# Four chained graph networks on one core: source-only matrices of the sheaf pass made in the first pass and kept in DRAM, node products cut into quarters

## The chip, the core and the metric

One core of a Trainium2 chip runs the whole program: TensorE (PE; its weight loads are shown apart as PEld), VectorE (DVE), ScalarE (ACT), GpSimd (POOL) and SyncE (SP, which only issues DMAs here), with sixteen DMA engines beside them. The metric is the device time of one execution in microseconds, the median of three runs.

## What is computed

Four graph networks follow one another on 12,500 nodes with 16 features and 400,000 edges, which come sorted by destination. Each adds its output to `x` after a layer norm and a ReLU: a GCN with two layers, a GAT with two layers, a sheaf layer and a relational GCN with two layers.

```
h = maximum(layernorm(x), 0);  x = x + gcn(h);   x = x + gat(h')
h = maximum(layernorm(x), 0);  x = x + sheaf(h); x = x + rgcn(h')

sheaf(x):
  xs, xd = x[src], x[dst]
  reflection(a, b) = relu([a, b] @ W1.T + b1) @ W2.T + b2
  F_s, F_d = householder(reflection(xs, xd)), householder(reflection(xd, xs))
  L = -F_s.T F_d;   coef = deg[src]**-0.5 * deg[dst]**-0.5
  msg_s, msg_d = coef * (L xd), coef * (L.T xs)
  out = relu(x - zeros.at[src].add(msg_s) - zeros.at[dst].add(msg_d))
```

The sheaf layer is the only one that adds messages at the source too, and the sources are in no order. So equal sources can lie anywhere in a group of 128 edges.

## The kernel before

Edge number e lies on partition e // 3125, so one column of 128 edges holds one edge from each partition. 25 columns (`C`) make a chunk, 125 chunks (`NCH`) make a pass, and a loop body holds five chunks (`NB` buffers, `NIT` = 25 turns). There are seven passes over all edges: GCN1, GCN2, GAT1, GAT2, SHEAF, REL1, REL2. In each, POOL gathers one row per edge, one column by one indirect DMA (`fetch_columns`, L582; the row numbers stand in `idx_chunk`). In GCN1, SHEAF and the REL passes it gathers all 25 columns; in the others PE and DVE look some up instead.

In GCN1, DVE does for each chunk (`edge_chunk`) a one-hot of edge types, selectors for the later look-ups (`make_selectors`, from rows that PE spreads at L836), one-hots of a histogram of sources (`count_step`, L1068 from `weight_lohi`), then waits for the chunk's gathers and scans the rows along the edges (`scans`, L1281), and at last hands POOL the row numbers of the chunk five ahead (L1272). SP stores the selectors and the scanned rows.

The sheaf pass runs as a software pipeline: step n works on chunk n as `front` and on chunk n-1 as `back`. DVE's order in a step is `sheaf_front` (L1480 to L1494: wait for the gathers, scan the destination's rows into `pair`), `messages` (L1068 and L1523 to L1541, on tiles of 128x800), then the sums at the source. The 25 columns are split in two for these:

- The last 11 (`DIRECT`) are summed by PE into PSUM, as a product of two one-hots: `lo_hot` (the low seven bits of the source) is the weight, and `src_product` (`src_products`, L1553: where the high part equals the tile's number, the message, else 0; 128x1568 elements, two buffers) is the moving side, in four parts of 400, 400, 384 and 384 elements (`to_src`, L976). DVE waits for a buffer until PE has used the column two before.
- The first 14 (`ADDED`) are added to tables in DRAM by POOL, one accumulating indirect DMA per column (`add_and_fetch`, L598). Such a DMA may name a row only once. So for each column a 128x128 matrix says which edges share a source: PE spreads the sources (`src_wide`, L953), DVE compares (`equality`: `ends<-ps`, then `node_rows<-ends,below` and the reduce L1505), and PE sums repeated rows (`repeats_summed`, L963). All but the first of equal ones go to spare rows (`rows_of_added` writes `add_idx`).

PE's order in a step: transposes of the pair (L923), a two-layer network on it (L932, L942, with ACT's ReLU at L767 between), `repeats_summed` of the back chunk, then `src_wide` and the columns of `to_src` in turn. POOL's order is fixed: 14 adds of chunk c, 25 fetches of chunk c+3 (`AHEAD`), then a wait until the adds have landed. SP stores the scanned rows of each chunk.

Waits are on semaphores written out by hand; each engine runs its instructions in the order of the code. `then` has DVE wait for its own last instruction.

## Time and profile before

| what | us |
|---|---|
| median of 3 runs (lowest, highest) | 31955.49 (31933.75, 31970.48) |
| the profiled execution's own time | 31973.62 |
| its span, first to last instruction | 31971.8 |
| GCN1 pass, about | 200 to 4100 of the span |
| sheaf pass, about | 14840 to 23510 of the span |

Busy shares over the span: POOL 75%, DVE 55%, PE 53%, ACT 7%. The chain that ended last is 60% POOL and 18% "issue" (time in which an engine waited for nothing that the profile shows), of which the fetch line L582 alone has 47% and the adds L598 9%. All times below are microseconds, means of one instruction nanoseconds. A timeline row is: start, length, engine, line, operation, output<-input, shape, count, and in brackets the idle time before it with what ended it. Rows that read "xN" with N above 1 run from the first start to the last end.

### The profile page before, as it was taken

To read this page: it belongs to the slowest core of one execution; us is meant where nothing else is said; L and a number is where in the kernel's file an instruction comes from. 1 tells how busy PE (TensorE), PEld (TensorE's weight loads), DVE (VectorE), ACT (ScalarE), POOL (GpSimd) and SP (SyncE) were. 2 spreads that over 40 slices of the span, in tenths; PEclk is the share of its full clock that TensorE was granted. 3 is DMA by queue.
4 is the path that set the end of the run, shared out by engine and by line. 5 is a ranking of instruction groups with operands and counts; after the bars stand their busy time and mean duration, and the time that the engine had idled before them with its cause. 6 is when DMAs were issued, how large, how long until landed. Compare 5 with 4: busy or idle time off the path is not lost.

```text
span 31971.8 us, 264276 instructions
## 1 busy us (share of the span) xinstructions
PE 16963.3 (53%) x79768; PEld 10311.8 (32%) x80093; DVE 17616.7 (55%) x36540; ACT 2095.0 (7%) x2818; POOL 24103.6 (75%) x22686
## 2 busy tenths in 40 slices
PE   1111169995777588885888888888860000100000
PEld 1111134442333233333666666666640000100000
DVE  4444447765777488884777777777753333211111
ACT  0000000001212111110000000000000000000000
POOL 6777777776777577776888888888867777677777
PEclk9999999997999699996777777777865555555555
DMA  1111111111222122221111111111111111100001
GB/s 51 54 53 45 39 30 40 40 35 41 59 59 59 29 51 50 50 49 12 12 12 12 12 12 12 11 12 11 12 42 30 29 30 29 30 14 13 13 13 13
DMA packets 1257893, 973.55 MB, mean 30 GB/s; under 512 B 683702, under 2 KB 1118998, under 8 KB 1252886
## 3 DMA queue, kind: packets, MB, share of 16 engines
q0 software_dynamic: 921760, 249.04, 9.9%
q1 hardware_dynamic: 203286, 415.70, 3.5%
q10 hardware_dynamic: 132192, 300.84, 2.8%
q8 instruction: 318, 5.21, 0.1%
q14 instruction: 337, 2.76, 0.0%
HBM read 491.96 MB, written 472.03 MB: 30 GB/s over the span
## 4 chain that ended last, share of the span: by engine, by line
POOL 60%; issue 18%; PE 16%; DVE 5%; DMA 0%; DVEq 0%; POOLq 0%; ACT 0%; SPq 0%; ACTq 0%
POOL work L582 47%; PE ps L898 10%; POOL acc L598 9%; PE ps L895 4%; DVE hn L1378 3%; POOL ends L640 2%; PE ps L869 1%; POOL spread L609 1%; DVE wide_lanes L1427 1%; PE ps L862 1%; DVE ps L1068 0%; POOL node_rows L576 0%; DVE work L1345 0%; DVE ends L1068 0%; DVE work L1068 0%
## 5 line engine op out<-in xcount | busy, mean ns | idle before, releaser
L582 POOL DMA_INDIRECT work<-table,idx_chunk x13500 | 13942.5, 1033 | 4153.9 <-issue 4113.5
L582 POOL DMA_INDIRECT work<-rel_table,idx_chunk x6250 | 5897.3, 944 | 1992.1 <-issue 1992.1
L898 PE MATMUL ps<-scratch,ends 128*128 128x462 bf16 (+3 forms) x29675 | 6451.7, 356 | 19.3 <-issue 0.2
L906 PE MATMUL ps<-stage,onehot_p 128*128 128x112 f32 (+4 forms) x196 | 100.6, 617 | 7872.0 <-DVE stage L1068 7872.0
L976 PE MATMUL ps<-ends,node_rows 128*128 128x400 f32 (+1 forms) x11000 | 3935.1, 510 | 188.7 <-DVE ends L1553 188.7
L898 PEld LDWEIGHTS ps<-scratch,ends 128*128 128x128 bf16 x30000 | 2758.9, 99 | 3048.2 <-issue 264.5
L598 POOL DMA_INDIRECT acc<-add_rows,add_idx x1750 | 3104.5, 1774 | 558.6 <-issue 532.9
L1068 DVE TENSOR_TENSOR work<-work,ps 128x200 f32<-128x200 f32 (+3 forms) x625 | 292.1, 467 | 5799.2 <-DMA work<-rel_table,idx_chunk 5774.3
L895 PE MATMUL ps<-scratch,ends 98*128 98x462 bf16 (+3 forms) x10000 | 2638.5, 358 | 1487.6 <-DVE node_rows L1378 844.6
L1553 DVE SCALAR_TENSOR_TENSOR ends<-iota_row,scratch 128x1568 f32<-128x1568 f32 x1375 | 2523.7, 1850 | 697.3 <-PE ps L976 677.9
L976 PEld LDWEIGHTS ps<-ends,node_rows 128*128 128x128 f32 x11000 | 2105.0, 198 | 1708.1 <-DVE ends L1553 342.4
L906 PEld LDWEIGHTS ps<-stage,onehot_p 128*128 128x128 f32 x196 | 49.1, 311 | 7921.4 <-DVE stage L1068 7921.4
L1281 DVE TENSOR_TENSOR_SCAN work<-ps,work 128x25 f32<-128x25 f32 x8000 | 1329.7, 249 | 1816.8 <-DMA work<-table,idx_chunk 1808.0
L1378 DVE TENSOR_REDUCE hn<-ps 128x33 f32<-128x924 f32 x2000 | 1941.4, 997 | 499.2 <-PE ps L898 453.9
L1345 DVE TENSOR_REDUCE work<-ps 128x16 f32<-128x1568 f32 x1000 | 1790.8, 1793 | 729.7 <-PE ps L898 707.9
L842 PE MATMUL ps<-scratch 128*128 128x98 bf16 x3250 | 383.4, 279 | 3216.2 <-DVE scratch L1068 3216.2
L895 PEld LDWEIGHTS ps<-scratch,ends 98*128 98x128 bf16 x10000 | 817.1, 99 | 2825.0 <-DVE node_rows L1378 1124.0
L1378 DVE TENSOR_REDUCE node_rows<-ps 128x19 f32<-128x950 f32 x1250 | 1420.8, 1145 | 443.0 <-PE ps L898 391.9
L932 PE MATMUL ps<-node_rows,w_refl 128*128 128x128 f32 (+1 forms) x6250 | 1329.1, 378 | 97.8 <-ACT scratch L767 97.5
L842 PEld LDWEIGHTS ps<-scratch 128*128 128x128 bf16 x3250 | 244.5, 131 | 3351.4 <-DVE scratch L1068 3351.4
L932 PEld LDWEIGHTS ps<-node_rows,w_refl 128*128 128x128 f32 (+1 forms) x6250 | 1200.4, 280 | 275.5 <-ACT scratch L767 128.6
L942 PEld LDWEIGHTS ps<-w_refl,scratch 128*128 128x128 f32 x6250 | 1092.0, 259 | 47.8
(286 smaller groups left out, 18101.9 us busy)
## 6 DMA issues: line engine op xcount, KB each, us to landing
work<-table,idx_chunk POOLq DMA_INDIRECT x13500, 2.4
ends<-sel ACTq DMA_DIRECT2D x375, 512.0 KB
work<-rel_table,idx_chunk POOLq DMA_INDIRECT x6250, 2.3
running<-work SPq DMA_DIRECT2D x125, 675.0 KB, 3.3
running<-work SPq DMA_DIRECT2D x375, 200.0 KB, 1.9
sel<-scratch SPq DMA_DIRECT2D x125, 512.0 KB, 2.7
running<-work SPq DMA_DIRECT2D x125, 425.0 KB, 3.2
running<-work SPq DMA_DIRECT2D x125, 400.0 KB, 2.5
```

Of the source, the lines that this page charges most:

```text
L582: pool.indirect_dma_start(rows[:, c, :], None, gathered[k], bass.IndirectOffsetOnAxis(ap=idx_chunk[b][:, c:c + 1], axis=0)).then_inc((s_go ...
L598: pool.indirect_dma_start(acc_tables[c], bass.IndirectOffsetOnAxis(ap=add_idx[b][:, c:c + 1], axis=0), add_rows[b][:, c, :], None, compute ...
L640: pool.indirect_dma_start(nodes(ends, w)[:, t, :], None, running[k], bass.IndirectOffsetOnAxis(ap=end_idx[:, t:t + 1], axis=0)).then_inc(s ...
L895: nc.tensor.matmul(dst, hi_T, elsewhere[k][0:NT, o:o + w], start=True, stop=False)
L898: last = nc.tensor.matmul(dst, lo_T, part[:, o:o + w], start=False, stop=part is table_parts[k][2])
L932: last = nc.tensor.matmul(ps_hidden[:, u * P:(u + 1) * P], w_refl1[0:kk, u, :], pair_T[0:kk, g * P:(g + 1) * P], start=True, stop=True)
L942: last = nc.tensor.matmul(ps_Y[:, 32 * col:32 * col + 32], hidden[g % 2][:, u * P:(u + 1) * P], w_refl2[:, :], start=True, stop=True)
L976: last = nc.tensor.matmul(part, lo_hot[:, q * P:(q + 1) * P], src_product[q % 2][:, at:at + n], start=False, stop=False, skip_group_check= ...
L1281: last = V.tensor_tensor_scan(cur[:, :, start + f], carry_on, values[:, :, f], prev[:, C - 1, start + f:start + f + 1], ALU.mult, ALU.add)
L1345: V.tensor_reduce(rows[:, :, 1 + fetched_of(k) + q], ps_found[q % 2].rearrange("p (t f) -> p f t", f=16), AX.X, ALU.min).then_inc(s_found_ ...
L1378: V.tensor_reduce(part[:, m, :], src.rearrange("p j (t f) -> p f j t", f=f), AX.XY, ALU.min).then_inc(s_found_taken[k], 1)
L1553: V.scalar_tensor_tensor(src_product[q % 2].rearrange("p (t f) -> p t f", f=16), bc_last(iota_row[:, 0:NT], 16), hi_c[:, q:q + 1], bc_mid( ...
```

## The change

Three tables in DRAM are new: `static_equal` (1792 floats per partition and chunk: the 14 matrices), `static_low` (1408 floats: the 11 low one-hots) and `static_rows` (14 row numbers). They depend on the sources alone. A new function `statics`, called in GCN1 between the selectors and the histogram, makes them for each chunk, and SP stores them. In the sheaf pass SP loads them for the next chunk: the matrices and rows once the repeated rows of this chunk are summed, the low one-hots once all 11 columns are used. From DVE's sheaf step `equality`, `rows_of_added`, the low one-hots and the copy of the sources go, from PE's `src_wide`; PE waits for the loads instead, and POOL for the row numbers. Each product is made by four instructions, one for each part that PE multiplies, and PE waits for each part.

```diff
+            sp.sem_inc(s_static_stored, 48)
 (SP, keep_running, GCN1)
+                            sp.wait_ge(s_static_made, i * NB + (b + 1))
+                            sp.dma_start(of_chunk(static_equal, i * NB + b), equal_made).then_inc(s_static_stored, 16)
+                            sp.dma_start(of_chunk(static_low, i * NB + b), low_made).then_inc(s_static_stored, 16)
+                            sp.dma_start(of_chunk(static_rows, i * NB + b), add_idx[b][:, :]).then_inc(s_static_stored, 16)
 (SP, the sheaf pass)
+            def load_for_sums(at):
+                c = chunk_of(at, 1)
+                sp.dma_start(equal, of_chunk(static_equal, c)).then_inc(s_equal_in, 16)
+                sp.dma_start(add_idx[at[2]][:, :], of_chunk(static_rows, c)).then_inc(s_add_rows_in[at[2]], 16)
+            def load_low(at):
+                sp.dma_start(lo_hot, of_chunk(static_low, chunk_of(at, 1))).then_inc(s_low_in, 16)
...
+                    if ahead:
+                        sp.wait_ge(s_summed, chunk_of(at, 1, 1))
+                        load_for_sums(ahead)
+                    sp.wait_ge(s_run[b], turn_of(at, 1, NIT * SHEAF + 1))
+                    sp.dma_start(kept[:, bass.ds(chunk_of(at, C), C), :], run_view(b, 16)).then_inc(s_kept[b], 16)
+                    if ahead:
+                        sp.wait_ge(s_q_used, chunk_of(at, DIRECT, DIRECT + 1))
+                        load_low(ahead)
 (POOL, add_and_fetch)
+                pool.wait_ge(s_add_rows_in[b], turn * 16 + 16)
 (PE, the loop of GCN1)
+                        for g in range(ADD4):
+                            pe.wait_ge(s_src_read, i * ADD4 + (g + 1))
+                            for u in range(added_of(g)):
...
+                                nc.tensor.matmul(dst, lo_all[:, at_u].to_broadcast([P, P]), ident_nt[:, :], start=True, stop=False)
+                                last = nc.tensor.matmul(dst, hi_all[:, at_u].to_broadcast([P, P]), ident_bf[:, :], start=False, stop=True)
+                            last.then_inc(s_src_wide, 1)
 (PE, sheaf_step)
+                    if g == 4 and back:
+                        pe.wait_ge(s_sums_read, chunk_of(back, 1, 1))
-                def src_wide(g):
...
+                    pe.wait_ge(s_equal_in, chunk_of(back, 16, 16))
...
+                    pe.wait_ge(s_low_in, chunk_of(back, 16, 16))
                     for q in columns:
-                        pe.wait_ge(s_q_ready, chunk_of(back, DIRECT, q + 1))
                         at = 0
-                        for part in acc_parts:
+                        for m, part in enumerate(acc_parts):
+                            pe.wait_ge(s_q_ready, chunk_of(back, DIRECT * 4, q * 4 + m + 1))
 (DVE, new, called in GCN1's edge_chunk after make_selectors)
+            def statics(c, b):
+                v.wait_ge(s_static_stored, c * 48 + 48)
+                then(V.tensor_copy(src_c, row_of_src[:, bass.ds(c * C, ADDED)]))
+                for g in range(ADD4):
...
+                    v.wait_ge(s_src_wide, c * ADD4 + (g + 1))
+                    then(tt(eq, src_rows_c[:, 0:n * P].rearrange("p (u q) -> p u q", q=P), bc_last(src_c[:, 4 * g:4 * g + n], P), ALU.is_equal))
+                    v.sem_inc(s_src_read, 1)
+                    then(tt(before, eq, bc_mid(below_c, n), ALU.mult))
+                    then(V.tensor_reduce(rank[:, 4 * g:4 * g + n], before, AX.X, ALU.add))
+                tt(low_made.rearrange("p (q n) -> p q n", n=P), bc_last(lo_all[:, bass.ds(c * C + ADDED, DIRECT)], P), bc_mid(lanes_c, DIRECT),
+                   ALU.is_equal)
+                then(ts(rank, rank, 0.5, None, ALU.is_lt))
+                then(ts(src_c, src_c, spare_node[:, 0:1], None, ALU.subtract))
+                then(tt(src_c, src_c, rank, ALU.mult))
+                then(ts(add_idx[b][:, :], src_c, spare_node[:, 0:1], None, ALU.add))
+                v.sem_inc(s_static_made, 1)
 (DVE, the sheaf pass: equality and rows_of_added are gone with their calls)
             def src_onehots(at):
-                V.tensor_copy(hi_c, hi_all[:, at_q])
-                v.wait_ge(s_q_used, chunk_of(at, DIRECT, 1))
-                then(tt(lo_hot.rearrange("p (q n) -> p q n", n=P), bc_last(lo_all[:, at_q], P), bc_mid(iota_bf[:, :], DIRECT),
-                        ALU.is_equal))
+                then(V.tensor_copy(hi_c, hi_all[:, bass.ds(chunk_of(at, C, ADDED), DIRECT)]))
...
             def src_products(at, columns):
                 for q in columns:
                     v.wait_ge(s_q_used, chunk_of(at, DIRECT, 1 + max(0, q - 1)))
-                    V.scalar_tensor_tensor(src_product[q % 2].rearrange("p (t f) -> p t f", f=16), bc_last(iota_row[:, 0:NT], 16),
-                                           hi_c[:, q:q + 1], bc_mid(y[:, ADDED + q, 0:16], NT),
-                                           ALU.is_equal, ALU.mult).then_inc(s_q_ready, 1)
+                    product = src_product[q % 2].rearrange("p (t f) -> p t f", f=16)
+                    first = 0
+                    for tiles in ACC_TILES:
+                        V.scalar_tensor_tensor(product[:, first:first + tiles, :], bc_last(iota_row[:, first:first + tiles], 16),
+                                               hi_c[:, q:q + 1], bc_mid(y[:, ADDED + q, 0:16], tiles),
+                                               ALU.is_equal, ALU.mult).then_inc(s_q_ready, 1)
+                        first += tiles
```

Where the instructions stand now. On DVE in the sheaf step, behind the messages (`ends` of 128x1568 is a product, `node_rows` of 128x1408 the low one-hots, `ends<-ps` with `node_rows<-ends,below` and L1505 one group of `equality`); before:

```order
L1068 TENSOR_TENSOR node_rows<-weight_lohi,iota_bf 128x1408
L1553 SCALAR_TENSOR_TENSOR ends<-iota_row,scratch 128x1568 x2
L1559 COPY add_rows<-ps 128x224
L1068 TENSOR_TENSOR ends<-ps,scratch 128x512
L1068 TENSOR_TENSOR node_rows<-ends,below 128x512
L1505 TENSOR_REDUCE scratch<-node_rows 128x4
L1553 SCALAR_TENSOR_TENSOR ends<-iota_row,scratch 128x1568
```

and now:

```order
L1598 CAST scratch<-weight_lohi 128x11
L1606 SCALAR_TENSOR_TENSOR ends<-iota_row,scratch 128x400 x2
L1606 SCALAR_TENSOR_TENSOR ends<-iota_row,scratch 128x384 x2
L1606 SCALAR_TENSOR_TENSOR ends<-iota_row,scratch 128x400 x2
L1606 SCALAR_TENSOR_TENSOR ends<-iota_row,scratch 128x384 x2
L1613 COPY add_rows<-ps 128x224
```

The one-hots and the four groups of equality are gone from between the products, and each product is four instructions of a quarter.

On PE in the sheaf step, from the repeated rows on (L963, now L1018); `ps<-ident,scratch` is `src_wide`, `ps<-ends,node_rows` a column of `to_src`; before:

```order
L963 MATMUL ps<-scratch,ends 128x16 x14
L953 MATMUL ps<-ident,scratch 128x128 x4
L976 MATMUL ps<-ends,node_rows 128x400 x2
L976 MATMUL ps<-ends,node_rows 128x384 x2
L932 MATMUL ps<-node_rows,w_refl 128x128 x4
L942 MATMUL ps<-w_refl,scratch 128x32 x4
L953 MATMUL ps<-ident,scratch 128x128 x4
```

and now:

```order
L1018 MATMUL ps<-scratch,ends 128x16 x14
L1032 MATMUL ps<-ends,node_rows 128x400 x2
L1032 MATMUL ps<-ends,node_rows 128x384 x2
L996 MATMUL ps<-node_rows,w_refl 128x128 x4
L1008 MATMUL ps<-w_refl,scratch 128x32 x4
```

The columns follow one another with only the network's groups between them.

On DVE in a chunk of GCN1, between the last selector (128x512 from `ps`) and the first one-hot of the histogram (128x640), where nothing stood before; now:

```order
L1370 COPY scratch<-row_of_src 128x14
L1121 TENSOR_TENSOR ends<-ps,scratch 128x512
L1121 TENSOR_TENSOR scratch<-ends,ps 128x512
L1379 TENSOR_REDUCE scratch<-scratch 128x4
...
L1121 TENSOR_TENSOR node_rows<-weight_lohi,ps 128x1408
L1125 TENSOR_SCALAR scratch<-scratch 128x14
L1125 TENSOR_SCALAR scratch<-scratch,spare_node 128x14
L1121 TENSOR_TENSOR scratch<-scratch 128x14
L1125 TENSOR_SCALAR add_idx<-scratch,spare_node 128x14
```

The group of three stands four times in a chunk, the last time with 128x256. The comparison with `below` and the low one-hots take one operand from PSUM here (`ps`), where the sheaf pass took both from SBUF.

## Rows read from the trace of the kernel before

**Rows 1.** Stretches, GCN1 and sheaf: us, each engine busy (instructions), clock, DMA share, GB/s.

```profile
200.00:4100.00 3900.00, 681.59 (x5129) 445.25 (x5129) 1803.39 (x5258) 0.00 (x0) 2945.48 (x3123) 1.00 0.18 48
14840.00:23510.00 8670.00, 7483.20 (x31256) 5612.48 (x31255) 6373.50 (x11103) 696.57 (x1240) 7170.22 (x4835) 0.80 0.15 12
```

**Rows 2.** Costliest groups in the sheaf pass: busy, mean ns | idle before, releaser.

```profile
L582 POOL DMA_INDIRECT work<-table,idx_chunk x3080 | 4062.1, 1319 | 938.6 <-issue 938.6
L598 POOL DMA_INDIRECT acc<-add_rows,add_idx x1750 | 3104.5, 1774 | 558.6 <-issue 532.9 <-DVEq L1560 22.1 <-DMA acc<-add_rows,add_idx 3.6
L1553 DVE SCALAR_TENSOR_TENSOR ends<-iota_row,scratch 128x1568 f32<-128x1568 f32 x1375 | 2523.7, 1850 | 697.3 <-PE ps L976 677.9
...
L1068 DVE TENSOR_TENSOR scratch<-scratch 128x800 f32<-128x800 f32 x750 | 732.7, 991 | 35.5
...
L1068 DVE TENSOR_TENSOR node_rows<-ends,below 128x512 f32<-128x512 f32 x372 | 258.6, 695 | 54.5
...
L1068 DVE TENSOR_TENSOR scratch<-scratch 128x400 f32<-128x400 f32 x375 | 204.5, 573 | 8.5
L1068 DVE TENSOR_TENSOR node_rows<-weight_lohi,iota_bf 128x1408 f32<-128x1408 bf16 x125 | 203.1, 1625 | 5.3
```

**Rows 3.** The chain that ended last, sheaf pass: start, us, what.

```profile
18250.87 2.87 POOL acc L598
...
18598.96 2.89 POOL acc L598
```

**Rows 4.** Waits in the sheaf pass: waited for, us in total, times, longest.

```profile
DVE scratch L1483 <- DMA work<-table,idx_chunk: 573.6, 120, 6.0
...
PE ps L976 <- DVE ends L1553: 188.7, 249, 0.9
...
POOL acc L598 <- DVEq L1560: 22.1, 1, 22.1
```

**Rows 5.** Timeline of POOL, one sheaf step.

```profile
18604.04 1.54 POOL L598 DMA_INDIRECT acc<-add_rows,add_idx  x1 [0.30 <-issue]
...
18610.34 0.94 POOL L582 DMA_INDIRECT work<-table,idx_chunk  x1 [0.30 <-issue]
...
18617.15 2.51 POOL L582 DMA_INDIRECT work<-table,idx_chunk  x1 [0.30 <-issue]
...
18635.55 2.04 POOL L582 DMA_INDIRECT work<-table,idx_chunk  x1 [0.30 <-issue]
```

**Rows 6.** Timeline of DVE, the same step.

```profile
18617.00 1.85 DVE L1553 SCALAR_TENSOR_TENSOR ends<-iota_row,scratch 128x1568 f32<-128x1568 f32 x1 [0.39 <-PE ps L976]
...
18634.92 3.62 DVE L1553 SCALAR_TENSOR_TENSOR ends<-iota_row,scratch 128x1568 f32<-128x1568 f32 x2
```

**Rows 7.** Timeline of PE, the same step.

```profile
18606.15 2.06 PE L953 MATMUL ps<-ident,scratch 128*128 128x128 f32 x8
...
18618.50 1.14 PE L953 MATMUL ps<-ident,scratch 128*128 128x128 f32 x8
...
18623.53 0.69 PE L953 MATMUL ps<-ident,scratch 128*128 128x128 f32 x4
...
18636.82 10.80 PE L976 MATMUL ps<-ends,node_rows 128*128 128x400 f32 x32 [0.70 <-DVE ends L1553]
```

**Rows 8.** Stretches of one step, the late part and the next early part.

```profile
18610.00:18650.00 40.00, 36.05 (x150) 22.83 (x148) 27.18 (x45) 1.74 (x3) 32.38 (x26) 1.00 0.11 16
18651.00:18677.00 26.00, 21.87 (x100) 21.12 (x101) 21.27 (x39) 3.88 (x7) 22.03 (x14) 0.50 0.21 5
```

**Rows 9.** Groups of instructions in GCN1.

```profile
L582 POOL DMA_INDIRECT work<-table,idx_chunk x3123 | 2946.4, 943 | 971.6 <-issue 951.4 <-DVE idx_chunk L1272 20.2
...
L1281 DVE TENSOR_TENSOR_SCAN work<-ps,work 128x25 f32<-128x25 f32 x1984 | 333.6, 256 | 1792.6 <-DMA work<-table,idx_chunk 1792.6
```

**Rows 10.** DMA issues: KB each, us from issue to landing.

```profile
spread<-ends ACTq DMA_DIRECT2D x29, 1563.0 KB
...
table<-node_rows SPq DMA_DIRECT2D x1, 1666.0 KB, 5.5
```

98 lines of the change are left out of this document (49 added, 49 removed).

## The prediction

> **What bounds the kernel now.** I first read the stretches by stage, since shares of the whole span mix passes with different limits. The change touches two stages, GCN1 and the sheaf pass. In the sheaf pass POOL is busy 7170 of 8670 us, and its 4830 DMAs each have 0.3 us of issue ahead of them, 1449 us more: together 99% [rows 1]. So POOL is the bound there, though DVE (74%) and PE (86%) look busy too. The groups by line give the price: a chunk costs POOL 25 fetches at 1.319 + 0.305 and 14 adds at 1.774 + 0.305, 40.6 + 29.1 = 69.7 us [rows 2]. The chain agrees: from one add to the same one five chunks later 348.09 us pass, 69.6 a chunk [rows 3]. In the waits, POOL waits for DVE once in the whole pass, while DVE waits 120 times for POOL's gathers, 573.6 us or 4.6 a chunk [rows 4]. So the loop of DVE and PE alone would take 69.6 - 4.6 = 65.0 us, and a gain on POOL beyond 4.6 us a chunk needs that loop to get shorter as well.
>
> The next question is why a fetch takes 1.319 us here and 0.943 in GCN1 [rows 9]. On POOL's timeline an undisturbed fetch has 0.94 and an undisturbed add 1.54, while others have 2 us and more [rows 5]. Laid beside DVE's timeline, the long ones are those that begin under a product: the fetch at 18617.15 began 0.15 after a product and ended at 18619.66, 0.81 after the product's end at 18618.85 [rows 5, 6]. So POOL is held at its start until DVE's instruction is over, and then needs its remaining 0.81. Two products that follow each other without a gap last 3.62 us. The fetch at 18635.55, begun under the first of them, ended at 18637.59. The first is over at about 18636.75 (1.85 after 18634.92, at most), and 0.82 behind that is the fetch's end: it got in at the border and did not wait for the second [rows 5, 6]. So what holds POOL is one instruction at a time.
>
> What is lost: (1.319 - 0.943) x 25 + (1.774 - 1.54) x 14 = 9.4 + 3.3 = 12.7 us a chunk. Without it POOL would need 25 x 1.248 + 14 x 1.845 = 57.0 us. A plain estimate accounts for it. A DMA that starts at any moment meets a product with the share of time that products take, and waits half of it on average. Two products in a row cost 3.62, so one holds 1.77; eleven hold 19.5 us, 39 x 19.5 / 69.6 = 10.9 DMAs meet one, each loses 0.885: 9.7 us. The low one-hots (1.625) take 0.9 x 0.8 = 0.7. The messages have six additions of 128x800 (750 in the pass), four of 128x400 and one of 128x425, all on two operands from SBUF, 8.0 us in pieces of 0.49 to 0.91: 4.5 DMAs x 0.42 = 1.9 [rows 2, 6]. In all 12.3, against 12.7 measured.
>
> **The change: products in quarters.** Eleven products become 44 instructions of 400 or 384 elements. DVE's own instruction of 128x400 takes 0.573 [rows 2]. Two products overlap by 0.08 (2 x 1.85 against 3.62), so I put a quarter at 0.49, and a product at 1.94 against 1.77. They hold 21.3 us a chunk, longer than now, but let POOL in four times as often: at a period of 62.2 us 39 x 21.3 / 62.2 = 13.4 DMAs meet a quarter, each loses 0.243, 3.2 us instead of 9.7. If POOL falls into step with the quarters, so that each hit costs a whole one, it is 6.5; if it falls into the borders, about 1.
>
> The Trainium skill's page "VectorE: DVE Perf Modes" speaks against small instructions (section on the TRN2 errata): a fixed latency is exposed between instructions, and tiles should have 512 elements or more. By it nothing would overlap and quarters would cost 4 x 0.57 = 2.28 instead of 1.94; POOL's loss would then be about 4.4 instead of 3.2 and the gain some 150 us smaller. The pair of products in 3.62 us disagrees with it in part, and I go by the pair.
>
> **What leaves the sheaf step.** DVE loses the low one-hots (1.625), four groups of equality and the row numbers. Of POOL's loss that takes away 0.7. The messages' share stays: 39 x 8.0 / 62.2 x 0.42 = 2.1. POOL then needs 57.0 + 3.2 + 2.1 = **62.3 us a chunk**, 62.2 with the rounding of the period above.
>
> PE loses `src_wide`: 2.06 + 1.14 + 1.14 + 0.69 = 5.0 us a chunk, all on the path from the messages to the last column [rows 7]. The loop of DVE and PE goes from 65.0 to 60.0 and stays under POOL's 62.2, so POOL remains the bound, narrowly. Its borders: PE waits four times a column for a part instead of once. If each further wait cost 0.1 us, that is 33 x 0.1 = 3.3, a loop of 63.3. On the other side PE waits today 188.7 us in the pass, 1.5 a chunk, for whole products [rows 4], and a quarter comes earlier: 58.5. In the late part of a step four columns take 10.80 us, 2.70 each [rows 7]; DVE makes a product in 1.94, so DVE stays ahead. The granted clock is 1.00 (2.4 GHz) in that part, and 0.50 (1.2 GHz) in the early part, behind PE's wait for the next chunk [rows 8]; that wait gets shorter, so nothing worse is expected.
>
> **What comes into the sheaf step.** SP loads 7168 + 5632 bytes a partition, 1.64 MB a chunk. A store of 1666 KB landed in 5.5 us [rows 10], and there are 62. The matrices are asked for one step ahead; the low one-hots once the last column is used, and PE needs them only behind the next transposes, network and messages, over 15 us later. Only SP's later waits are queued behind, and its store of the scanned rows is needed five chunks on. So nothing on the path. POOL's wait for the row numbers is for a load of the step before: nothing. If cover were gone, a late load would cost its 5 us a chunk, 600 us in the pass.
>
> **What comes into GCN1.** POOL is the bound here too: 943 + 305 ns a fetch, 31.2 us a chunk, without any loss [rows 9]. DVE waits 1792.6 us for gathers, 14.5 a chunk. `statics` costs, by the same instructions in the sheaf pass: three groups of 3 x 0.69 and one of 3 x 0.43, 7.5; the low one-hots 1.6; five small ones 1.0; 0.07 between dependent ones, 1.2: **11.3 us, under 14.5** [rows 2, 9]. PE's spread of a group runs while DVE does the two other instructions of the last one. So it hides behind POOL, with 3.2 us to spare, and each us beyond would cost 125. Who waits then is first the hand-over of row numbers, which is five chunks ahead. The new instructions that compare or multiply take one operand from PSUM, as GCN1's present ones do, under which POOL keeps its 943. Only a few of 14 elements have both in SBUF, about 0.1 us a chunk: **10 us** in the pass; bounds 0 and 2 us a chunk, 250. The stores of 1.64 MB a chunk go beside the gathers. Today 29 DMAs of 1563 KB from ACT do so in this pass [rows 10], and the mean fetch is still 943.
>
> **The sum.** (69.6 - 62.2) x 125 = 925 less 10: 915 us. From the profiled execution's 31,973.6 (span 31,971.8) that is 31,059. Its time lies 18 us over the median of 31,955.5, from which I count: **31,040 us**, period 62.2.
>
> **Rivals.**
> 1. *DVE and PE become the bound.* With the 44 waits of PE, or late instructions behind the larger transfers, the loop takes 64 to 66. For it: only 2.2 us lie between the loops; against: the waits are for data made ahead. Gain (69.6 - 65) x 125 = 575: 31,390.
> 2. *POOL meets almost only borders, and PE keeps its full clock.* Floor 57.0 + 2.1 for the messages, period 59 to 60: gain 1,260, 30,690. For it: PE waits less for the next chunk; against: quarters still fill a third of the time.
> 3. *Slower: POOL is held through the whole run of quarters,* since they follow each other without a wait. Place: under the products; price: 11 x 1.94 = 21.3 us of holds of 1.94, 39 x 21.3 / 70 x 0.97 = 11.5 in place of 9.7 + 0.7, period 70.2: +75, with GCN1 +85: 32,040. It decides if POOL is let in only where DVE pauses; with two quarters to a hold the period is still some 65. The change would then not do what it says. Against it stands the pair of products.
> 4. *PE falls to half clock for whole steps.* Eleven columns at 5.4 instead of 2.7 add 30 us to the loop of 60, period 90: 34,500. Today's clock of 1.00 in the late part speaks against it.
>
> **Chances.** Forecast (period 60.5 to 64) 0.62, rival 1 0.15, rival 2 0.14, rival 3 0.06, rival 4 0.03. The range is 30,650 to 31,480: it takes in rival 2 and rival 1 up to a period of 65.8, and leaves out 3 and 4 and the ends. A measurement of this kernel tells about 0.2%, 64 us, from no change. Faster 0.91 (forecast, rivals 1 and 2), same 0.02 and slower 0.07 (rivals 3 and 4; rival 3 lies on the border of the two).
>
> **What would show it.** In the new profile: POOL's mean fetch in the sheaf pass near 1.08 us and add near 1.67 (now 1.319 and 1.774); DMAs under a quarter longer by at most 0.5; quarters that start 0.49 apart; DVE still waiting for gathers, 2 us a chunk; 125 chunks in some 7,780 us; GCN1 within 10 us of 3,900, and DVE's wait there near 3 us a chunk. The prediction is wrong if POOL waits for DVE in the sheaf pass (rival 1), if long DMAs last through several quarters (rival 3), or if POOL waits for row numbers in GCN1.

## The result: faster, by a third of what was forecast

The changed kernel takes 31,671.4 us (median of 4 runs, 31,657.4 to 31,677.7) against 31,944.6 us of the kernel before on the same chip: a ratio of 0.9914, interval 0.9896 to 0.9931. It is faster by 273 us; 915 were forecast, and the time lies above the range. The profiled execution of after took 31,675.1 us (span 31,673.3), 298.6 less than that of before.

The profile of after, stretch by stretch. First GCN1 and the sheaf pass (us, busy time of each engine with its instructions, granted clock, DMA share, GB/s), which answer to [rows 1]:

```profile
200.00:4100.00 3900.00, 1186.68 (x8618) 810.89 (x8618) 3070.82 (x7505) 0.00 (x0) 2946.47 (x3122) 0.57 0.32 101
14910.00:23230.00 8320.00, 7075.76 (x27783) 5177.08 (x27783) 5635.23 (x12987) 696.73 (x1240) 6822.09 (x4838) 0.78 0.23 37
```

The groups of the sheaf pass (busy, mean ns | idle before, releaser), against [rows 2]:

```profile
L637 POOL DMA_INDIRECT work<-table,idx_chunk x3081 | 3800.8, 1234 | 938.9 <-issue 938.6 <-DVEq L1615 0.3
L654 POOL DMA_INDIRECT acc<-add_rows,add_idx x1750 | 3014.9, 1723 | 555.7 <-issue 532.9 <-DVEq L1615 17.7 <-DMA acc<-add_rows,add_idx 5.1
...
L1606 DVE SCALAR_TENSOR_TENSOR ends<-iota_row,scratch 128x400 f32<-128x400 f32 x2750 | 1622.8, 631 | 1367.7 <-PE ps L1032 1331.6 <-issue 4.7
L1606 DVE SCALAR_TENSOR_TENSOR ends<-iota_row,scratch 128x384 f32<-128x384 f32 x2750 | 1568.6, 611 | 0.0
```

Its waits, against [rows 4]:

```profile
DVE scratch L1557 <- DMA work<-table,idx_chunk: 764.0, 121, 26.4
...
PE ps L1032 <- DVE ends L1606: 42.4, 123, 0.4
...
POOL acc L654 <- DVEq L1615: 17.7, 1, 17.7
```

These rows show three things. POOL is still the bound: 4831 DMAs with 0.3 us of issue ahead of each fill the pass, and it waits for DVE once. The loop of DVE and PE did get shorter: at a period of 66.8 us (median) DVE waits 764.0 / 125 = 6.1 us a chunk for gathers, so by this estimate the loop alone needs 60.7, with 60.0 forecast. And POOL's mean fetch fell only from 1.319 to 1.234 us and the add from 1.774 to 1.723, where 1.08 and 1.67 were forecast. So the missing gain is in what holds POOL.

Where it is, POOL's timeline of one step shows at once; below it is DVE's, of the same microseconds (start, us):

```profile
18283.14 0.94 POOL L637 DMA_INDIRECT work<-table,idx_chunk  x1 [0.30 <-issue]
18284.38 1.18 POOL L637 DMA_INDIRECT work<-table,idx_chunk  x1 [0.30 <-issue]
18285.87 1.31 POOL L637 DMA_INDIRECT work<-table,idx_chunk  x1 [0.31 <-issue]
18287.48 5.60 POOL L637 DMA_INDIRECT work<-table,idx_chunk  x1 [0.30 <-issue]
```

```profile
18283.57 8.69 DVE L1606 SCALAR_TENSOR_TENSOR ends<-iota_row,scratch 128x400 f32<-128x400 f32 x16
18292.17 0.17 DVE L1554 CAST scratch<-same 128x25 f32 x1
```

The last four products are 16 quarters in one run without a pause. Two fetches that begin in its first half take 1.18 and 1.31 us: held to the next border, as forecast. The third begins at 18287.48, under the eighth quarter, and ends at 18293.08, 0.82 after the run's end at 18292.26. An undisturbed fetch takes 0.94, and the holds end some 0.12 before an instruction's recorded end: this one was held through nine quarters, 4.6 us. A hold like this stands in 123 of the 125 chunks.

Adding up, over the trace, what each DMA of POOL in the sheaf pass takes beyond 0.944 (fetch) or 1.543 (add), by what lay over its start:

| | held to the end of the one product or quarter | held past it | other | first to last fetch |
|---|---|---|---|---|
| before | 1147 us | 0 | 393 | 8599.5 us |
| after | 390 us | 570 us (123 DMAs) | 234 | 8252.0 us |

The short holds came to 390 / 123 = 3.2 us a chunk, as forecast. The 570 us of long holds are what was not in the sum at all.

The rest of the shortfall is elsewhere. From the first fetch of the second attention pass, whose code is the same, to the first of the sheaf pass the profile of after needs 3774.9 us, that of before 3698.8: 76 us lost. GCN1 is as forecast: 3901.6 us from its first to its last fetch, 3900.4 before. Its rows, against [rows 9], show POOL's fetch unchanged and the statics under DVE's wait, 345.7 us of 1792.6 being left (2.8 a chunk; 3.2 were forecast):

```profile
L637 POOL DMA_INDIRECT work<-table,idx_chunk x3122 | 2947.0, 944 | 971.1 <-issue 950.9 <-DVE idx_chunk L1325 20.2
...
L1334 DVE TENSOR_TENSOR_SCAN work<-ps,work 128x25 f32<-128x25 f32 x1984 | 334.0, 256 | 345.7 <-DMA work<-table,idx_chunk 345.7
```

TensorE's mean granted clock in GCN1 is 0.57 and was 1.00; it is on no path there, and the pass is as long as before.

In sum: 347.5 us gained in the sheaf pass, 1 lost in GCN1, 76 lost around the second attention pass, and 28 gained in small pieces between the passes make the 298.6 of the profiles.

### The profile page after: what moved, and what is told of

It reads as the page before. It is cut to its first block, busy times and chain, and to the rows that moved or that the text cites. A ratio compares the mean times of both kernels' runs of the same rounds, so it can differ in the third digit from the quotient of the medians.

```text
span 31673.3 us, 278853 instructions
## 1 busy us (share of the span) xinstructions
PE 17087.8 (54%) x80093; PEld 10232.9 (32%) x80093; DVE 18141.3 (57%) x40666; ACT 2095.5 (7%) x2818; POOL 23756.4 (75%) x22686
## 4 chain that ended last, share of the span: by engine, by line
POOL 60%; issue 18%; PE 16%; DVE 5%; DMA 0%; DVEq 0%; POOLq 0%; ACT 0%; SPq 0%; ACTq 0%
POOL work L637 47%; PE ps L962 10%; POOL acc L654 9%; PE ps L959 4%; DVE hn L1451 3%; POOL ends L696 2%; PE ps L933 1%; POOL spread L665 1%; DVE wide_lanes L1500 1%; PE ps L926 1%; DVE ps L1121 0%; POOL node_rows L631 0%; DVE work L1418 0%; DVE ends L1121 0%; DVE scratch L1121 0%
## 5 line engine op out<-in xcount | busy, mean ns | idle before, releaser
L637 POOL DMA_INDIRECT work<-table,idx_chunk x13500 | 13682.1, 1013 | 4182.4 <-issue 4106.7
L1032 PE MATMUL ps<-ends,node_rows 128*128 128x400 f32 (+1 forms) x11000 | 4067.6, 525 | 42.6 <-DVE ends L1606 42.4
L1606 DVE SCALAR_TENSOR_TENSOR ends<-iota_row,scratch 128x400 f32<-128x400 f32 (+1 forms) x5500 | 3037.4, 621 | 1367.7 <-PE ps L1032 1331.6
L654 POOL DMA_INDIRECT acc<-add_rows,add_idx x1750 | 3014.9, 1723 | 555.7 <-issue 532.9
L1451 DVE TENSOR_REDUCE hn<-ps 128x33 f32<-128x924 f32 x2000 | 1940.5, 997 | 572.6 <-PE ps L962 469.7
L1451 DVE TENSOR_REDUCE node_rows<-ps 128x19 f32<-128x950 f32 x1250 | 1420.8, 1145 | 439.0 <-PE ps L962 384.8
L900 PE MATMUL ps<-ident_nt,weight_lohi 128*128 128x128 bf16 x1750 | 463.5, 286 | 1517.8 <-DVEq L1377 1517.8
L1008 PE MATMUL ps<-w_refl,scratch 128*128 128x32 f32 x6250 | 1065.5, 321 | 0.0
```

The costliest lines, as they stand in the source:

```text
L637: pool.indirect_dma_start(rows[:, c, :], None, gathered[k], bass.IndirectOffsetOnAxis(ap=idx_chunk[b][:, c:c + 1], axis=0)).then_inc((s_go ...
L654: pool.indirect_dma_start(acc_tables[c], bass.IndirectOffsetOnAxis(ap=add_idx[b][:, c:c + 1], axis=0), add_rows[b][:, c, :], None, compute ...
L1008: last = nc.tensor.matmul(ps_Y[:, 32 * col:32 * col + 32], hidden[g % 2][:, u * P:(u + 1) * P], w_refl2[:, :], start=True, stop=True)
L1032: last = nc.tensor.matmul(part, lo_hot[:, q * P:(q + 1) * P], src_product[q % 2][:, at:at + n], start=False, stop=False, skip_group_check= ...
L1451: V.tensor_reduce(part[:, m, :], src.rearrange("p j (t f) -> p f j t", f=f), AX.XY, ALU.min).then_inc(s_found_taken[k], 1)
L1606: V.scalar_tensor_tensor(product[:, first:first + tiles, :], bc_last(iota_row[:, first:first + tiles], 16), hi_c[:, q:q + 1], bc_mid(y[:, ...
```

## Experiments

The theory that these rows suggest (**A**): at the borders between back-to-back DVE instructions with two operands in SBUF, POOL is let in only early in the run; a request that comes later is held to the run's end. Rivals: the hold goes with TensorE's answers and the waits among the last quarters (**B**), or with a transfer that falls in the same place (**C**).

### Each half of the change alone

The first kernel is the one before with the products in quarters and nothing else; the second is the changed one with whole products.

> The kernel before with the products in quarters and nothing else of the change: no tables in DRAM, all one-hots are made in the sheaf pass as before. If quarters and tables act apart, as the sum of the prediction has it, the products' stall falls from 9.7 to the 8.1 us per chunk measured in the changed kernel and the low one-hots keep their 1.3: 69.6 - 1.6 = 68.0 us per chunk, about 31,750 us. If the quarters alone bring the whole gain measured: 66.9 per chunk and 31,670 us. If the tables bring it all: 69.6 and 31,945 us.

> The changed kernel with whole products again, the tables in DRAM kept. If quarters and tables act apart: the products' stall is 9.7 us per chunk again, the low one-hots' 1.3 stays away, 69.6 - 1.3 = 68.3 us per chunk, about 31,790 us. If the tables bring nothing in the sheaf pass: 31,945 us, plus up to 10 for the stores in the first pass. If the tables bring all of the gain: 31,670 us.

The edit to the kernel before (on PE the wait for `s_q_ready` goes into the loop over the parts); the second kernel is the changed one with this taken back:

```diff
-V.scalar_tensor_tensor(src_product[q % 2].rearrange("p (t f) -> p t f", f=16), bc_last(iota_row[:, 0:NT], 16),
-                       hi_c[:, q:q + 1], bc_mid(y[:, ADDED + q, 0:16], NT),
-                       ALU.is_equal, ALU.mult).then_inc(s_q_ready, 1)
+for tiles in ACC_TILES:
+    V.scalar_tensor_tensor(product[:, first:first + tiles, :], bc_last(iota_row[:, first:first + tiles], 16),
+                           hi_c[:, q:q + 1], bc_mid(y[:, ADDED + q, 0:16], tiles),
+                           ALU.is_equal, ALU.mult).then_inc(s_q_ready, 1)
+    first += tiles
```

Quarters alone: 31,665.6 us, ratio 0.9907 (0.9891 to 0.9924), as much as the whole change. Tables alone: 31,740.2 us, 0.9932 (0.9915 to 0.9949). The two do not add: 277 us and 202 us each alone, 273 us together. In the trace the first to last fetch of the sheaf pass takes 8328.0 us with quarters and 8306.3 with tables, 271.5 and 293.2 less than before; together 347.5. The holds of the quarters kernel are 387 us short and 483 us long (123 DMAs of 3.93 us). With the tables added the long ones become 4.63 us each, because the fetch that is caught now comes mostly under the eighth quarter of the run (120 of 123) and before mostly under the tenth (78 of 123): 87 us. So which fetch is caught, and how early, is a matter of how POOL and DVE stand to each other in the step. In the kernel with the tables alone nothing is held past one product (1043 us of short holds, 205 other). So in this pass the two gains fall 217 us short of their sum: 87 are the longer holds, and about 100 are short holds that the tables alone take off whole products (1147 to 1043) and that no longer exist once the products are in quarters (387 and 390).

The 76 us around the second attention pass came with the tables: 3774.2 us there with tables alone, 3699.1 with quarters alone.

### One column copied in between

> The changed kernel with one instruction more on VectorE: a copy of one column between the second and the third of the last four products, so that its unbroken run of 16 quarters becomes two runs of 8. Theory A (in an unbroken run of quarters GpSimd gets in at a border only early on; a request that comes after some seven borders is held to the run's end): the fetch of 5.6 us that stands once in each chunk goes, 66.85 us per chunk fall by about 4.4 to 62.5, over 120 chunks some 530 us, to about 31,140 us. Theory B (the hold goes with what the last eight quarters wait for and with how they are handed to VectorE, not with the length of the run): the fetch stays long in the second run, period 65 to 67, 31,500 to 31,700 us. Theory C (a transfer or a store that falls at the same place holds the fetch): nothing changes, 31,670 us.

```diff
-  src_products(back, range(ADD4 + 3, DIRECT))
+  src_products(back, range(ADD4 + 3, ADD4 + 5))
+  V.tensor_copy(rank_gap, iota_p[:, :])
+  src_products(back, range(ADD4 + 5, DIRECT))
```

31,325.0 us, ratio 0.9803 (0.9786 to 0.9819), 346 us less than the changed kernel, for one added instruction of 0.14 us. POOL and then DVE around the run:

```profile
17505.77 1.18 POOL L638 DMA_INDIRECT work<-table,idx_chunk  x1 [0.30 <-issue]
17507.25 1.30 POOL L638 DMA_INDIRECT work<-table,idx_chunk  x1 [0.30 <-issue]
17508.86 1.29 POOL L638 DMA_INDIRECT work<-table,idx_chunk  x1 [0.31 <-issue]
17510.46 1.38 POOL L638 DMA_INDIRECT work<-table,idx_chunk  x1 [0.30 <-issue]
17512.14 2.37 POOL L638 DMA_INDIRECT work<-table,idx_chunk  x1 [0.30 <-issue]
```

```profile
17504.95 4.39 DVE L1607 SCALAR_TENSOR_TENSOR ends<-iota_row,scratch 128x400 f32<-128x400 f32 x8
17509.26 0.14 DVE L1648 COPY scratch<-iota_p 128x1 f32<-128x1 f32 x1
17509.32 4.38 DVE L1607 SCALAR_TENSOR_TENSOR ends<-iota_row,scratch 128x400 f32<-128x400 f32 x8
```

The fetch at 17508.86, under the eighth quarter, now gets in at that quarter's end, where the copy stands: 1.29 us instead of 5.60. So it was no transfer (C falls), and DVE need not pause for it: the quarter behind the copy starts 0.06 after the copy's start. But theory A in its plain form was off too. Two eights should have held nothing past a quarter, and the fetch at 17512.14, under the sixth quarter of the second eight, is held to the end (2.37 us), in 114 chunks; one under the third got in 114 times of 118. So the copy opens the borders again, but for fewer quarters than the start of a run does. Holds: 479 us short, 190 long; the period is 64.2 us, not 62.5.

### The scans put between the products

> The changed kernel with the 16 scans for the sums over targets cut into four groups of four, one ahead of each of the products 6 to 9 (before: eight scans, product 6, eight scans, products 7 to 10), so that no unbroken run has more than 8 quarters and something that is not a quarter, for 0.7 us or more, stands between the runs. Theory A (a request that comes late in an unbroken run of quarters is held to the run's end; early on it gets in at the next border): the long holds go, 66.85 us per chunk become 62 to 62.5, about 31,140 us, less than with the one-column copy (64.2). Theory B (the long hold goes with the end of a chunk's products, with TensorE's or the queues' state there): a long hold stays in the last run of 8, period 64 to 67, 31,320 to 31,670 us.

```diff
-  dst_sums(back, range(0, 8)); src_products(back, [ADD4 + 2]); dst_sums(back, range(8, 16)); dst_summed(back)
-  src_products(back, range(ADD4 + 3, DIRECT))
+  dst_sums(back, range(0, 4)); src_products(back, [ADD4 + 2]); dst_sums(back, range(4, 8))
+  src_products(back, [ADD4 + 3]); dst_sums(back, range(8, 12)); src_products(back, [ADD4 + 4])
+  dst_sums(back, range(12, 16)); dst_summed(back); src_products(back, range(ADD4 + 5, DIRECT))
```

31,292.3 us, ratio 0.9793 (0.9777 to 0.9810). The same instructions in another order take 379 us off; theory A had put the time at 31,140. The long holds are gone (one of 2250 DMAs that begin under a quarter lost more than 0.9 us), the short ones rise from 390 to 581 us, because POOL now meets quarters in the time in which it stood (2250 meetings in the pass, 1667 in the changed kernel): 371 less in all, and the pass went from 8252.0 to 7865.9. Its mean fetch and add:

```profile
L637 POOL DMA_INDIRECT work<-table,idx_chunk x3079 | 3427.2, 1113 | 938.4 <-issue 938.4
L654 POOL DMA_INDIRECT acc<-add_rows,add_idx x1750 | 2994.4, 1711 | 560.2 <-issue 532.7 <-DVEq L1615 22.9 <-DMA acc<-add_rows,add_idx 4.3
```

The period is 63.7 us, above the 62 to 62.5 that were expected: the short holds are 4.7 us a chunk instead of 3.2. This is nearest to what the prediction had in mind, and its period of 62.2 would have been 1.5 too short even so.

### The runs by themselves

> The kernel before with instructions added in the last two passes, whose results nobody uses: in each chunk runs of the products' instruction (two operands in SBUF, one result in SBUF), back to back, without waits: 16 of 400 columns, 24 of 256, 48 of 128, 8 of 800, or 8 of 400 + a copy of one column + 8 of 400, each run twice with a copy in between that is waited for. In the first of the two passes each adds to a semaphore, in the second none. TensorE and ScalarE are idle there. Theory A1 (a count: GpSimd is let in at the first borders of a run, some seven, and later not): fetches are held to the run's end from about the eighth instruction on, whatever its width, so that 8 of 800 hold none. Theory A2 (a time: let in for the first 4 us of a run): from the eighth on at 400 columns, the eleventh at 256, the sixteenth at 128, the fifth at 800. Theory B (waits and TensorE's answers in the sheaf pass do it): no fetch is held over a border here. The time itself tells nothing here; with A some 100 to 400 us are lost in each of the two passes.

```diff
+n, tiles = ((16, 25), (24, 16), (48, 8), (8, 50), (8, 25))[b]
+for j in range(n):
+    o = 256 + j * tiles * 16
+    V.scalar_tensor_tensor(scratch[:, o:o + tiles * 16].rearrange("p (t f) -> p t f", f=16),
+                           bc_last(iota_row[:, 0:tiles], 16), iota_p[:, 0:1], bc_mid(iota_row[:, 0:16], tiles),
+                           ALU.is_equal, ALU.mult)
```

With TensorE and ScalarE idle and no waits inside a run the holds are the same, so B falls. A run of 16 and one of 48, POOL's row ahead of DVE's in each:

```profile
30077.76 1.33 POOL L583 DMA_INDIRECT work<-rel_table,idx_chunk  x1 [0.31 <-issue]
30079.40 6.25 POOL L583 DMA_INDIRECT work<-rel_table,idx_chunk  x1 [0.30 <-issue]
...
30163.91 11.11 POOL L583 DMA_INDIRECT work<-rel_table,idx_chunk  x1 [0.30 <-issue]
```

```profile
30076.01 8.82 DVE L1480 SCALAR_TENSOR_TENSOR scratch<-iota_row,iota_p 128x400 f32<-128x400 f32 x16
...
30161.34 12.73 DVE L1480 SCALAR_TENSOR_TENSOR scratch<-iota_row,iota_p 128x128 f32<-128x128 f32 x48
```

Counted over both passes, requests that were held past the end of the instruction under which they came, by that instruction's place in the run:

| columns (run) | 1st to 6th | 7th | 8th to 10th | 11th on |
|---|---|---|---|---|
| 800 (8) | 0 of 307 | 0 of 43 | 0 of 57 (the 8th is the last) | |
| 400 (16) | 0 of 215 | 10 of 11 | 90 of 90 | none came: POOL was held |
| 256 (24) | 0 of 134 | 21 of 66 | 8 of 37 | 71 of 74 |
| 128 (48) | 0 of 124 | 0 of 1 | 27 of 80 | 73 of 73 |

In the run of 400 with a copied column behind the eighth: 0 of 73 at the eighth, 1 of 90 at the third behind the copy, 96 of 96 at the fourth to the sixth. What was held was held to the run's last instruction (or, from the seventh of the first eight, to the copy). It is a count more than a time (A1): 800 columns hold nothing through 7.7 us, while 128 columns close after about 2.5. But it is no sharp one: the borders close between the seventh and the eleventh instruction, later at 256 and 128 columns than at 400. The run of 800 ends with its eighth instruction, so it speaks against a time and can't show where a count would close it. In the sheaf pass with the quarters alone, the border behind the seventh of a run of 16 let in 78 of 80 requests, the one behind the eighth none of 34. Whether an instruction adds to a semaphore made no difference. The time of this run says nothing (34,586.6 us). What counts inside the chip, and why a copied column gives back only about three, stays open.

### The second operand taken out of SBUF

> The changed kernel with the tile numbers that the quarters compare against read from PSUM, so that a quarter has one operand in SBUF and not two; a copy of 98 columns per chunk puts them there. Theory A (it is the second SBUF operand that holds GpSimd): no fetch or add is held by a product any more, the 974 us of holds (8.1 us per chunk) go, GpSimd would need about 58.7 us per chunk, and the loop of VectorE and TensorE with some 61 to 63 us becomes the bound: 31,100 us, and GpSimd then waits for VectorE. Rival (any VectorE instruction that writes SBUF at this rate holds it): the holds stay, 66.9 us per chunk, 31,670 us or a little more.

```diff
+tiles_c = ps_hist[:, 0:NT]
...
+if front:
+    v.wait_ge(s_pair_S, chunk_of(front, 2, 2))
+then(V.tensor_copy(tiles_c, iota_row[:, 0:NT]))
...
-V.scalar_tensor_tensor(product[:, first:first + tiles, :], bc_last(iota_row[:, first:first + tiles], 16),
+V.scalar_tensor_tensor(product[:, first:first + tiles, :], bc_last(tiles_c[:, first:first + tiles], 16),
```

The place is the PSUM bank of `ps_pair`, in which the kernel before spreads the source rows (`src_wide`) during the products and which the change leaves free then.

30,739.1 us, ratio 0.9624 (0.9608 to 0.9640): 1203 us less than before, 930 less than the changed kernel, and the best of the versions that were timed more than once. A run of 16 quarters, with POOL's adds beside it, DVE's row last:

```profile
18044.24 1.54 POOL L655 DMA_INDIRECT acc<-add_rows,add_idx  x1 [0.30 <-issue]
18046.09 1.54 POOL L655 DMA_INDIRECT acc<-add_rows,add_idx  x1 [0.31 <-issue]
18047.94 1.54 POOL L655 DMA_INDIRECT acc<-add_rows,add_idx  x1 [0.30 <-issue]
```

```profile
18043.75 8.63 DVE L1607 SCALAR_TENSOR_TENSOR ends<-ps,scratch 128x400 f32<-128x400 f32 x16
```

Of 1902 DMAs that begin under a quarter the holds are 9 us in all. The trace of before had shown the same in a smaller place: 248 DMAs that begin under its comparison `ends<-ps,scratch` (128x512, one operand in PSUM) lose 0.1 us in all, 258 under the messages' additions of 128x800 (both in SBUF) lose 106. A quarter takes as long as before (8.63 for 16, 8.69 with both in SBUF). The period is 59.2 us. POOL's two groups, then its wait for DVE and DVE's for the gathers:

```profile
L638 POOL DMA_INDIRECT work<-table,idx_chunk x3085 | 3136.8, 1017 | 940.2 <-issue 936.8 <-DVEq L1616 3.4
L655 POOL DMA_INDIRECT acc<-add_rows,add_idx x1750 | 2736.7, 1564 | 580.3 <-issue 533.1 <-DVEq L1616 47.2
```

```profile
POOL acc L655 <- DVEq L1616: 47.2, 2, 28.5
```

```profile
DVE scratch L1558 <- DMA work<-table,idx_chunk: 26.5, 1, 26.5
```

POOL's price is now 25 x (1.017 + 0.305) + 14 x (1.564 + 0.305) = 59.2 us a chunk, the whole period, and before its adds it waits for DVE twice in the pass. But DVE waits for gathers only once, so the loop of DVE and PE needs about 59 too, and POOL alone is no longer the bound. Theory A had put that loop at 61 to 63 and the time at 31,100. One thing that came differently is PE's clock: its mean granted clock over the pass is 0.86, against 0.78 in the changed kernel (a mix of the two levels, 1.2 and 2.4 GHz), a matmul of the network (128x128) takes 316 ns instead of 380, and PE's wait for the next pair falls from 989.5 to 254.9 us. No run takes this apart from the rest.

> The kernel with the tile numbers in PSUM, its products whole again instead of in quarters (the tables in DRAM stay). Theory A (GpSimd is held by the second SBUF operand alone): a product with one SBUF operand holds nothing however long it takes, the holds stay away, and the pass keeps the 59.2 us per chunk at which GpSimd is the bound: 30,740 us, within 60. Rival (without quarters the loop of VectorE and TensorE, whose matmuls then wait for whole products, comes back as the bound): 61 to 63 us per chunk, 30,950 to 31,200 us, and GpSimd waits for VectorE. Rival (a long VectorE instruction holds GpSimd whatever its operands): 64 to 67 us per chunk, 31,300 to 31,700 us.

With whole products the same kernel takes 30,787.6 us, ratio 0.9632 (0.9616 to 0.9648), period 59.4: the same within the intervals. A product of 1.849 us with one operand from SBUF holds nothing. So with the operand moved, cutting the products brings nothing; what can stay useful of the change is what the tables took out of the step: the tests of equality, and with them the use of this PSUM bank. In the kernel before `src_wide` uses this bank during the products, and a version with the operand in PSUM and without the tables wasn't tried. So how much of the 1203 us needs the tables is not shown.

### The second attention pass

At the end of DVE's loop in that pass (L1507 is its last line, L1451 the first; L1434 and L1378 in before) DVE waits longer in after than in before ("remote" means that the profile names nothing that ended the wait). The rows of before and of after, and the place in the timeline of after:

```profile
DVE hn L1378 <- DVE work L1434: 15.6, 24, 0.7
```

```profile
DVE hn L1451 <- remote: 74.3, 23, 3.4
```

```profile
12297.82 1.07 DVE L1507 TENSOR_REDUCE work<-hn 128x132 f32<-128x528 f32 x1
12302.06 2.15 DVE L1451 TENSOR_REDUCE hn<-ps 128x33 f32<-128x924 f32 x2 [3.17 <-remote]
```

In the trace DVE's branch back to the loop's head is followed by the next instruction after 2.8 us in after and 0.29 in before, at each of the 23 branches back. A turn of the loop takes 136.0 us instead of 132.7: DVE is on that pass's path, and the turn loses the 2.5 us of the branch and 0.7 more, whose cause is not shown. (At the end of each turn of GCN1's loop the same takes 3.4 us in every kernel here; POOL is the bound there, and it costs nothing.) The question was whether it is where the loop stands in DVE's program.

> The kernel with the tile numbers in PSUM, with 22 empty instructions more on VectorE ahead of the second attention pass, outside of every loop. In all runs with the DRAM tables the branch back to the head of VectorE's loop in that pass takes 2.8 us, in the two without them 0.29 us; the tables make VectorE's program ahead of that loop 106 instructions longer, and the 22 make it 128. Theory A (it is where the loop stands in VectorE's program): the branch takes 0.3 us again, the 74 us of that wait go, 30,739 - 72 = 30,667 us, unless another loop's branch becomes long where VectorE is the bound. Rival (it is the length of the whole program, or what the tables do to the DMA queues): the wait stays, 30,740 us.

> The kernel before with 106 one-column memsets on VectorE ahead of the loop of the second attention pass, which puts that loop where it stands in the changed kernel, without tables, quarters or any new transfer. Theory A (the place in VectorE's program): the branch back takes 2.8 us in each of the 24 turns instead of 0.29, the pass and what follows it up to the sheaf pass lose about 70 us, 32,015 us. Rival (the tables or the length of the first loop): the branch stays at 0.29 us, and only some 7 us for the memsets are added, 31,950 us.

> The kernel with tile numbers in PSUM and whole products, with 22 one-column memsets on VectorE ahead of the loop of the second attention pass, outside of every loop. Theory A (the 2.8 us of the branch back in that loop come from where the loop stands in VectorE's program): moved by 22 instructions the branch may be short again, and then the pass loses its 74 us: about 30,670 us. Rival (it is something else that the tables brought): the branch keeps its 2.8 us, and the time is that of the kernel without the memsets, within 40 us. That the branch stays long at this one other place speaks against the place only weakly.

> Whole products with the tile numbers in PSUM, and 45 one-column memsets on VectorE ahead of the loop of the second attention pass. If the place of that loop in VectorE's program decides how long its branch back takes, it should be short (0.3 us) at some of the places tried: 22, 45 and 100 instructions further. Then the 74 us of that wait go, about 30,715 us. If it stays at 2.8 us at all of them, the place is not what decides, and 30,790 us stay.

> As the last, with 100 memsets: 0.3 us for the branch and about 30,715 us if the place decides and this one is a good one; 2.8 us and 30,790 us if not.

```diff
+if k == GAT2:
+    for m in range(n):
+        V.memset(scratch[:, 6790 + m:6791 + m], 0.0)
```

Here n is 22, 45 or 100, and 106 in the kernel before; the first kernel has 22 empty instructions in the same place.

The 22 empty instructions changed nothing (30,747.4 us, 0.9623; they leave no record in the trace, so whether they moved the loop is not seen). 22 memsets didn't either: 30,775.2 us, 0.9631, branch 2.8 us. The kernel before with 106 kept its short branch (31,959.7 us, 3702.4 from the pass's first fetch to the sheaf pass's). But with 45 and with 100 ahead of it the branch is short, and the stretch falls from 3777.2 us to 3702.7 and 3699.4; the times, of one run each, are 30,720.6 and 30,684.6 us. With 100 the same place reads:

```profile
12113.04 1.07 DVE L1508 TENSOR_REDUCE work<-hn 128x132 f32<-128x528 f32 x1
12114.78 2.22 DVE L1452 TENSOR_REDUCE hn<-ps 128x33 f32<-128x924 f32 x2 [0.66 <-DVE work L1508]
```

So it is the place: nothing but memsets outside the loop was added. The padded kernel before doesn't speak against it, since its 106 memsets do not bring the loop to the place that it has in after. The engine's waits and register instructions are instructions too, and in the trace, with each loop counted once, 152 more instructions of DVE stand ahead of this loop in after than in before. By that count the branch is short at 0, 106, 197 and 252 instructions behind the place in before, and long at 152 and 174. What makes a place good or bad is not shown.

## Why the prediction was wrong

**What bounds the kernel** was right, and so was the price of a chunk on POOL. **GCN1** was right: 1 us lost where 10 were forecast. **The tables' loads** cost nothing in the step, and the **loop of DVE and PE** came to 60.7 (60.0 forecast); PE's waits for parts are 42.4 us in the pass, where those for whole products were 188.7. Rivals 1, 2 and 4 didn't come with the change; with the operand in PSUM the period is that of rival 2, 59 to 60, together with the higher clock of PE that it names.

**The step that failed** is the sentence "So what holds POOL is one instruction at a time." It was read from a pair of products [rows 5, 6], and for pairs it is true. In the kernel before no run is longer than two, since a product has to wait for a buffer; the change itself makes runs of 16, and no row showed one. The sum then used the rule for the border of a pair at all 44 quarters. What stood in its place: the borders of a run are open for the first six instructions, and closed from somewhere between the seventh and the eleventh on. That is 570 us in the pass, 4.6 us a chunk, against 0. Rival 3 had a mechanism of this kind, with a chance of 0.06, but all or nothing ("if POOL is let in only where DVE pauses"), and it priced a run as the four quarters of one product, 1.94 us, where the run that holds is of four products, 8.69 us. Its own sum is also off: 11.5 in place of 10.4 on 69.6 gives 70.7, and not 70.2. The truth lies between, and the pair that was held against rival 3 could not decide it: it was evidence about the first border, not about the fifteenth.

**Sizes.** The period of after is 57.0 + 3.2 + 4.6 + 1.9 (234 us of other holds) = 66.7, with 66.8 measured. The 4.6 is the whole of the miss in this pass. That the short holds came to the forecast 3.2 is in part luck: POOL stood 4.6 us a chunk in the long hold, and where that hold is gone (the scans between the products) it meets 18 quarters a chunk instead of the 13.4 of the sum, and the short holds are 4.7. A quarter was put at 0.49 and came every 0.546 (400 columns) or 0.529 (384), 2.15 for a product instead of 1.94. DVE had the room for it, so this cost little. The Trainium skill's page "VectorE: DVE Perf Modes" (section on the TRN2 errata) speaks of a fixed latency exposed between instructions; the trace agrees in direction, with some 0.1 us for each further instruction, and the estimate of 2.28 that the prediction made by its rule lies nearer to the measured 2.15 than my 1.94.

**What was not in the sum:** the branch of a loop whose code the change doesn't touch, 76 us of loss, 72 of them in the turns of that loop.

**The independence of the parts** was assumed too: the quarters and the tables were added up, and on the chip the quarters alone bring as much as both (277 and 273 us) and the tables alone 202. In the sheaf pass the sum of the two falls short by 217 us: 87 because the tables move the caught fetch two quarters ahead in the run, about 100 because both shorten the same short holds. The branch is lost with the tables in either case.

## What to carry to other kernels

Where GpSimd issues indirect DMAs beside VectorE, look at VectorE's instructions with two operands in SBUF: moving one operand to PSUM, where a bank was free, was worth more here (930 us on top) than cutting the instructions, and made the cutting needless. If they are cut, keep the runs short or put other work between them; the same instructions in another order gained 379 us. A rule read from a pair holds for a pair: ask whether the change makes a pattern that the trace of before doesn't contain.

## What the runs showed of the hardware

- A GpSimd indirect DMA that begins under a VectorE instruction with two SBUF operands waits for its end, and at a border of a back-to-back run it gets in only early: of 780 requests under the first six instructions of the isolated runs none was held further, and 90 of 90 under the eighth to tenth of a run of 16 were held to its end; under 48 short ones a fetch took up to 11.6 us. The Trainium skill's page "SBUF — State Buffer" (section "Who interferes with whom") says that a VectorE instruction with two SBUF inputs contends with a GpSimd instruction that reads SBUF, and, of VectorE's two-port modes, that whoever issues first gets the shared ports for the whole instruction while the other is blocked fully; the trace agrees that there is a hold, and shows it go on beyond the instruction, over nine of them in the sheaf pass and over some forty in the runs of 48. The same section says that an instruction with at most one SBUF input, outside the two-port modes, doesn't contend; the trace agrees: 9 us of holds in 1902 meetings.
- A backward branch on VectorE took 0.29 or 2.8 us for the same loop, by how many instructions stood ahead of it. The Trainium skill's page "Runtime: NRT & Kernel Launch" (section "Instruction fetch mechanics") says that a taken branch whose target is out of the fetched window has to wait for a fetch; that pads of 45 and 100 instructions shorten the branch fits this, and no run here shows the fetch itself.
